# Attention softmax on a fused VectorE operation, with the division ahead of the transposes, and a reordered top-2 prologue

## The chip, the cores and the metric

One NeuronCore of one Trainium2 chip runs the whole program in one launch. The metric is device time in microseconds (us), median of several executions. Engine names are those of the profile: PE is TensorE, PEld its weight loads, DVE is VectorE, ACT is ScalarE, POOL is GpSimd, SP is SyncE, which here only issues DMAs.

## The reference, cut to what matters

Four residual stages over x of 4 x 256 tokens by 256: a token-chosen expert FFN, a routed FFN (top 4 of 16), an attention, and a top-2-of-8 expert FFN. The change touches the last two. "rms" below is the mean-square norm of each head with its weight.

```
# attention: 16 query heads, 4 key/value heads, head size 128; keys = 256 context + 256 own (causal)
q, k, k_ctx = rope(rms(h @ wq)), rope(rms(h @ wk)), rms(ctx @ wk_ctx)
scores = q @ concat(k_ctx, k).T / sqrt(128) + mask      # mask: own keys after the query are -inf
probs  = softmax(scores)                                # rows of 256 + 256 keys
x = x + (probs @ concat(v_ctx, v)) @ wo
# top-2 FFN
weights, selected = top_k(softmax(h @ gate_w + gate_b), 2); weights /= weights.sum()
comb[token, selected] = weights
x = x + sum_e comb[:, e] * (gelu(h @ w1[e] + b1[e]) @ w2[e] + b2[e])
```

## The kernel before, in words

Products are made in three passes of fp32r matmuls (`product`, lines 88 to 90): every operand is split in a high part, written by ACT (`..._hi`), and a low part, a subtraction on DVE (`..._lo`).

**Attention.** Work is cut into 16 groups g, one for each of the 4 key/value heads (kv) with each of the 4 batches (b). A group has 8 units n = 0 to 7: query head n // 2, query tile j = n % 2 of 128 rows. Even units have 384 keys, odd ones 512. The order is written by hand: each engine runs its own `step(g, b, n, kv)` for n = 0 to 7 in every group, then 11 more steps for what is left over. All engines run their queues in order, and semaphores join them. `ahead(work, g, b, n + 1)` does the work of a later unit in this step. In step n:

- PE: `scores` of unit n + 2 into bank j (in step 6 late), then what lies between (`turn_qk` at n = 0 and 4, `project` of group g + 2 at n = 2 and 6, `values`, `project_out` of the group before), then `turn_p`, the transposes of the probabilities of unit n. The mask is added to the scores by one more matmul in bf16 (line 1138), a 128 x 128 identity times a triangle of large negative numbers. Scores into a bank wait for `exp_done` of the unit two before.
- DVE: `pT_lo` of unit n - 1, `row_max` of unit n + 2 (line 1298, a reduction over the scores in PSUM), then what lies between: `qkT_lo`, `sum_squares`, `add_rope`, `v_lo`, `oT_lo`, and `add_out`.
- ACT: `exp` of unit n + 1. It is first a 1-column activation that makes the bias (row maximum times the norm factor r, line 1029), then the exponential from PSUM with r as its scale and the row sum as accumulator (line 1034). Then what lies between (`copy` of projections, `qkT_hi`, `v_hi`, `oT_hi`), and at the end `pT_hi` of unit n (line 1042).
- POOL: squares, rope products and the power that makes r.

`project_out` multiplies one head's output with its slice of wo into bank 7 (both query tiles), and `add_out` (line 1320) multiplies each tile by 1 / row sum and adds it to x, twice per head, before the next head may use the bank. One reciprocal of 128 x 8 per group (line 1311) makes the factors. In steps b = 1 and b = 2 the weights of the next kv head are split (lines 984, 989 on ACT; 1242, 1246 on DVE).

`copy(g + 2, 0)` on ACT at n = 3 waits until DVE has done `v_lo` of group g + 1 at n = 2 (its buffer is the same).

**Top-2 prologue.** DVE chooses two experts (`choose`), makes the two weights (`weights`), and computes where each pick goes (`places`). PE multiplies one-hot rows to get token numbers by slot (line 1736), transposes the combine matrix (line 1741), gets row weights (line 1745), and makes the sum of the b2 biases for 8 token tiles (line 1751, fp32 matmuls). DVE adds these to x (`add_b2`, line 1802), splits the first weights (`w_lo`, line 1777), and the first expert matmuls follow.

## Time and profile before

| | |
|---|---|
| median of 3 runs | 892.27 us (891.49 to 893.49) |
| the profiled execution | 893.72 us, its span 891.9 us |
| PE busy | 812.1 us, 91% of the span |
| PEld | 701.1 us, 79% |
| DVE | 714.3 us, 80% |
| ACT | 499.6 us, 56% |
| POOL | 350.8 us, 39% |
| mean granted clock of PE | 0.955 |

The span is what the profile shows; the time of an execution is slightly more. The attention's unit loop runs from about 272 us to 650 us, its leftover steps to 665 us, the top-2 prologue to 705 us, and the expert matmuls to the end. An engine's busy time is made of intervals that can overlap: the next instruction often starts before the interval of the one before is over, so costs in a queue are also read from start to start.

### The profile page before, as it was taken

To read this page: it belongs to the slowest core of one execution; us is meant where nothing else is said; L and a number is where in the kernel's file an instruction comes from. 1 tells how busy PE (TensorE), PEld (TensorE's weight loads), DVE (VectorE), ACT (ScalarE), POOL (GpSimd) and SP (SyncE) were. 2 spreads that over 40 slices of the span, in tenths; PEclk is the share of its full clock that TensorE was granted. 3 is DMA by queue.
4 is the path that set the end of the run, shared out by engine and by line. 5 is a ranking of instruction groups with operands and counts; after the bars stand their busy time and mean duration, and the time that the engine had idled before them with its cause. 6 is when DMAs were issued, how large, how long until landed. Compare 5 with 4: busy or idle time off the path is not lost. (4 is left out here: it accounts for less than half of the span.)

```text
span 891.9 us, 15859 instructions
## 1 busy us (share of the span) xinstructions
PE 812.1 (91%) x5183; PEld 701.1 (79%) x5183; DVE 714.3 (80%) x1456; ACT 499.6 (56%) x1079; POOL 350.8 (39%) x404
## 2 busy tenths in 40 slices
PE   4898999999667999999999999999975899999995
PEld 3676788888555888888888888887753799999995
DVE  5775798887896898889888998898776488888882
ACT  2112433223136786778776777777623387777772
POOL 2101122122345665466554565554010344455423
PEclk9998999999889999999999999999985699999998
DMA  6001011110100010001000100000024678799832
GB/s 225 1 0 36 19 53 37 52 53 18 47 1 1 25 48 1 1 16 34 25 1 1 41 3 1 1 1 1 1 70 168 205 231 225 176 263 232 218 61 25
DMA packets 24248, 58.37 MB, mean 65 GB/s; under 512 B 5160, under 2 KB 11696, under 8 KB 23664
## 3 DMA queue, kind: packets, MB, share of 16 engines
q1 hardware_dynamic: 18128, 48.56, 17.0%
q0 software_dynamic: 5760, 7.87, 5.6%
q10 hardware_dynamic: 288, 1.05, 0.4%
q8 instruction: 38, 0.62, 0.3%
q14 instruction: 34, 0.28, 0.1%
HBM read 51.43 MB, written 6.03 MB: 64 GB/s over the span
## 5 line engine op out<-in xcount | busy, mean ns | idle before, releaser
L1042 ACT ACTIVATE PT_hi<-bank 128x384 fp32r<-128x384 f32 (+1 forms) x128 | 69.8, 545 | 85.2 <-PE bank L1147 85.1
L1034 ACT ACTIVATE probs<-bank,exp_bias,r 128x384 f32<-128x384 f32 (+1 forms) x128 | 92.9, 726 | 4.2
L1298 DVE TENSOR_REDUCE negmax<-bank 128x1 f32<-128x384 f32 (+1 forms) x128 | 78.8, 616 | 10.6 <-PE bank L1138 10.4
L1581 POOL DMA_INDIRECT out_x<-d_y_rows,d_scatter_index x30 | 50.8, 1693 | 90.8 <-DVE d_y_rows L1796 86.2
L1305 DVE TENSOR_TENSOR PT_lo<-bank,PT_hi 128x384 fp32r<-128x384 f32 (+1 forms) x128 | 78.9, 616 | 9.3 <-ACT PT_hi L1042 9.3
L1777 DVE TENSOR_TENSOR d_w_lo<-d_w_raw,d_w_hi 128x1024 fp32r<-128x1024 f32 x60 | 73.4, 1225 | 7.3 <-ACT d_w_hi L1610 6.7
L957 POOL TENSOR_TENSOR r<-means,c_minus_half 128x6 f32<-128x6 f32 x32 | 46.0, 1436 | 69.2 <-DVE means L1262 69.2
L88 PE MATMUL bank<-d_hT_of_slot_hi,d_w_lo 128*128 128x256 f32 x240 | 69.4, 289 | 2.7 <-DVE d_hT_of_slot_lo L1787 2.7
L948 POOL TENSOR_TENSOR squares<-q_rows 128x512 f32<-128x512 f32 x32 | 33.3, 1042 | 97.4 <-ACT kv_rows L999 96.5
L1147 PE MATMUL bank<-ident,probs 128*128 128x128 f32 x448 | 70.3, 274 | 0.8 <-DVE PT_lo L1305 0.8
L89 PE MATMUL bank<-d_hT_of_slot_lo,d_w_hi 128*128 128x256 f32 x240 | 68.3, 284 | 0.0
L90 PE MATMUL bank<-d_hT_of_slot_hi,d_w_hi 128*128 128x256 f32 x240 | 68.1, 284 | 0.0
L89 PE MATMUL bank<-d_w_lo,d_aT_hi 128*128 128x256 f32 x240 | 67.1, 280 | 0.0
L90 PE MATMUL bank<-d_w_hi,d_aT_hi 128*128 128x256 f32 x240 | 67.0, 279 | 0.0
L88 PE MATMUL bank<-d_w_hi,d_aT_lo 128*128 128x256 f32 x240 | 67.0, 279 | 0.0
L88 PE MATMUL bank<-kT_hi,qT_lo 128*128 128x384 f32 (+1 forms) x128 | 55.2, 432 | 12.7 <-ACT probs L1034 12.3
L1320 DVE SCALAR_TENSOR_TENSOR x<-bank,exp_rtotal,x 128x256 f32<-128x256 f32 x128 | 55.6, 476 | 11.2 <-PE bank L90 11.2
L1782 DVE TENSOR_TENSOR d_aT_lo<-d_gelu,d_aT_hi 128x512 fp32r<-128x512 f32 x60 | 41.4, 690 | 22.4 <-ACT d_aT_hi L1627 22.2
L717 DVE SCALAR_TENSOR_TENSOR x<-bank,b_comb_of_expert,x 128x256 f32<-128x256 f32 x136 | 56.3, 476 | 3.1 <-PE bank L90 1.3
L1147 PEld LDWEIGHTS bank<-ident,probs 128*128 128x128 f32 x448 | 52.7, 141 | 7.6 <-issue 1.0
L88 PE MATMUL bank<-hT_hi,b_w_lo 128*128 128x512 f32 x136 | 55.1, 405 | 3.7 <-PEq L267 2.8
L90 PE MATMUL bank<-hT_hi,b_w_hi 128*128 128x512 f32 x136 | 54.4, 400 | 0.0
(269 smaller groups left out, 2800.4 us busy)
## 6 DMA issues: line engine op xcount, KB each, us to landing
d_w_raw<-in_wd SPq DMA_DIRECT2D x60, 512.0 KB, 5.1
b_w_raw<-in_wb SPq DMA_DIRECT2D x17, 384.0 KB, 3.1
c_w_raw<-in_wqkv SPq DMA_DIRECT2D x4, 1024.0 KB, 4.9
c_wo_raw<-in_wo SPq DMA_DIRECT2D x4, 512.0 KB, 3.7
ctxT_raw<-in_ctxT ACTq DMA_DIRECT2D x2, 512.0 KB, 6.9
x<-in_x SPq DMA_DIRECT2D x2, 512.0 KB, 7.2
h_rows<-h SPq DMA_DIRECT2D x2, 512.0 KB, 5.6
out_x<-x SPq DMA_DIRECT2D x1, 1024.0 KB, 8.3
```

The lines of the kernel that those rows point to most:

```text
L88: pe.matmul(out, ll, rh, start=first, stop=False, skip_group_check=shared)
L89: pe.matmul(out, lh, rl, start=False, stop=False, skip_group_check=shared)
L90: return pe.matmul(out, lh, rh, start=False, stop=last, skip_group_check=shared)
L717: v.scalar_tensor_tensor(x[:, t, :], y, mine[:, slot, t:t + 1], x[:, t, :], ALU.mult, ALU.add).then_inc(added, 1)
L1034: act.activation(probs[:, slot, 0:keys], banks[slot][:, 0:keys], ACT.Exp, bias=bias[:, slot:slot + 1], scale=r[:, b % 4, n % 2, n // 2:n / ...
L1042: act.activation(PT[0][:, n // 4, 0:kt, n // 2 % 2, j * P:j * P + P], banks[2 + j][:, 0:kt * P].rearrange("p (k n) -> p k n", k=kt), ACT.C ...
L1147: ins = pe.transpose(banks[2 + j][:, k * P:k * P + P], probs[:, j, k * P:k * P + P], ident[:])
L1298: v.tensor_reduce(negmax[:, slot:slot + 1], banks[slot][:, 0:keys], AX_X, ALU.max, negate=True).then_inc(s["negmax_done"], 1)
L1305: v.tensor_tensor(PT[1][at], banks[2 + j][:, 0:kt * P].rearrange("p (k n) -> p k n", k=kt), f32(PT[0][at]), ALU.subtract).then_inc(s["pT_l ...
L1320: v.scalar_tensor_tensor(x[:, t, :], banks[7][:, j * D:j * D + D], rtotal[:, g % 2, n:n + 1], x[:, t, :], ALU.mult, ALU.add).then_inc(s["o ...
L1581: p.indirect_dma_start(out=out, in_=y[:, i % 2, t, :], in_offset=None, compute_op=ALU.add, out_offset=bass.IndirectOffsetOnAxis(ap=scatter ...
L1777: v.tensor_tensor(w[1][:, q % RING], raw[:, q % RING], f32(w[0][:, q % RING]), ALU.subtract).then_inc(s["w_lo"], 1)
```

## The change

- `scores` has no mask matmul. DVE's `row_max` is one fused operation: (scores + mask) x r for each element, written to SBUF as `minus_scores`, with its minimum over the row as `minus_highest`. The sign is turned in the rope constants (scale -SCALE), and the mask is a constant of 128 x 512 in SBUF. Scores wait now for `highest_done`, not `exp_done`. Row maxima are double buffered and wait for `exp_done` of the unit two before.
- `exp` on ACT reads `minus_scores` from SBUF with scale -1 and bias `minus_highest`; the 1-column bias activation is gone.
- New `row_sum` on DVE: a reciprocal of 128 x 1 for each unit, n + 1 in step n, between `pT_lo` and `row_max`. New `divide` on ACT: probabilities times that reciprocal, before `pT_hi` of the step. `turn_p` waits for `probs_ready`.
- `project_out` runs over heads 0 and 1 (half 0), then 2 and 3 (half 1), for query tile j, and all heads accumulate in bank 7. `add_out` is one addition of 128 x 512 for each group, at n = 2.
- Top-2 prologue: `combined` before `places`; splitting the pick weights moves into `place_weights`; on PE the transposes of the combine matrix and the first quarter of the b2 sums stand before the token matmuls; ACT copies the transposed combine matrix before its weight splits.

```diff
@@ attention, scalar
-                act.activation(bias[:, slot:slot + 1], negmax[:, slot:slot + 1], ACT.Copy,
-                               scale=r[:, b % 4, n % 2, n // 2:n // 2 + 1]).then_inc(s["bias_ready"], 1)
-                act.wait_ge(s["bias_ready"], u + 1)
+                act.wait_ge(s["highest_done"], u + 1)
                 at_least(act, s["p_turned"], u - 1)
-                at_least(act, s["rtotal_done"], g - 1)
-                act.activation(probs[:, slot, 0:keys], banks[slot][:, 0:keys], ACT.Exp,
-                               bias=bias[:, slot:slot + 1], scale=r[:, b % 4, n % 2, n // 2:n // 2 + 1],
-                               accum_out=total[:, g % 2, n:n + 1]).then_inc(s["exp_done"], 1)
+                at_least(act, s["probs_ready"], u - 1)
+                act.activation(probs[:, slot, 0:keys], minus_scores[:, slot, 0:keys], ACT.Exp,
+                               bias=minus_highest[:, slot:slot + 1], scale=-1.0,
+                               accum_out=total[:, slot:slot + 1]).then_inc(s["exp_done"], 1)
+
+            def divide(g, b, n):
+                u, slot, keys = g * UNITS + n, n % 2, keys_of(n % 2)
+                act.wait_ge(s["rtotal_done"], u + 1)
+                act.activation(probs[:, slot, 0:keys], probs[:, slot, 0:keys], ACT.Copy,
+                               scale=rtotal[:, slot:slot + 1]).then_inc(s["probs_ready"], 1)
@@ attention, tensor
-                at_least(pe, s["exp_done"], u - 1)
+                at_least(pe, s["highest_done"], u - 1)
                 out = banks[j]
                 product(pe, out[:, 0:keys], both(qT, ALL, b % 2, h, slice(j * P, j * P + P)),
-                        both(kT, ALL, b % 2, slice(0, keys)), True, False, shared=True)
-                pe.matmul(out[:, keys - P:keys], ident16[:], above16[:], start=False, stop=True,
-                          skip_group_check=True).then_inc(s["scores_ready"], 1)
+                        both(kT, ALL, b % 2, slice(0, keys))).then_inc(s["scores_ready"], 1)
@@ tensor, step
                 if n == 3 and lies(g - 1):
-                    project_out(g - 1, before, 0)
-                if n == 5 and lies(g - 1):
-                    project_out(g - 1, before, 1)
+                    project_out(g - 1, before, 0, 0)
+                if n == 4 and lies(g - 1):
+                    project_out(g - 1, before, 1, 0)
@@ attention, vector
-                v.tensor_reduce(negmax[:, slot:slot + 1], banks[slot][:, 0:keys], AX_X, ALU.max,
-                                negate=True).then_inc(s["negmax_done"], 1)
+                at_least(v, s["exp_done"], u - 1)
+                v.tensor_tensor_reduce(minus_scores[:, slot, 0:keys], banks[slot][:, 0:keys],
+                                       weights.above[:, KEYS - keys:], r[:, b % 4, n % 2, n // 2:n // 2 + 1],
+                                       MASKED, ALU.add, ALU.min,
+                                       minus_highest[:, slot:slot + 1]).then_inc(s["highest_done"], 1)
+            def row_sum(g, b, n):
+                u, slot = g * UNITS + n, n % 2
+                v.wait_ge(s["exp_done"], u + 1)
+                at_least(v, s["probs_ready"], u - 1)
+                v.reciprocal(rtotal[:, slot:slot + 1], total[:, slot:slot + 1]).then_inc(s["rtotal_done"], 1)
+
+            def add_out(g, b):
+                v.wait_ge(s["out_done"], g + 1)
+                at_least(v, s["out_added"], g)
+                at = slice(2 * (b % B), 2 * (b % B) + 2)
+                v.tensor_tensor(x[:, at, :], banks[7][:].rearrange("p (j d) -> p j d", j=2), x[:, at, :],
+                                ALU.add).then_inc(s["out_added"], 1)
@@ top-2, vector
             weights()
+            combined()
             places()
-            combined()
+            place_weights()
             row_tokens()
-            place_weights()
+            add_b2(0)
             w_lo(0)
             w_lo(1)
             row_weights()
-            for i in range(4):
+            for i in range(1, 4):
                 add_b2(i)
```

The queue of DVE in a steady group, steps 2 to 4, before. Names are the tiles: out <- in.

```order
L1311 RECIPROCAL exp_rtotal<-exp_total 128x8 [waits c_exp_done]
L1320 SCALAR_TENSOR_TENSOR x<-bank,exp_rtotal,x 128x256 [waits c_out_added,c_rtotal_done,c_out_done]
L1320 SCALAR_TENSOR_TENSOR x<-bank,exp_rtotal,x 128x256
L1305 TENSOR_TENSOR PT_lo<-bank,PT_hi 128x4x128 [waits c_pT_hi]
L1298 TENSOR_REDUCE negmax<-bank 128x1 [waits c_bias_ready,c_scores_ready]
L1271 TENSOR_TENSOR qk<-rope_cos,rope_sin 128x640 [waits c_qk_turned,c_r_ready,c_roped]
L1272 SCALAR_TENSOR_TENSOR qk<-kv_rows,r,headnorm 128x128
L1276 TENSOR_SCALAR qk<-qk,r 128x128 [waits c_rope_added,c_vector_own]
L1251 TENSOR_TENSOR V_lo<-kv_rows,V_hi 128x2x128 [waits c_v_hi] x2
```

The same place after:

```order
L1307 TENSOR_TENSOR PT_lo<-bank,PT_hi 128x4x128 [waits c_pT_hi]
L1314 RECIPROCAL exp_rtotal<-exp_total 128x1 [waits c_probs_ready,c_exp_done]
L1298 ISA minus_scores,minus_highest<-bank,above,r 128x384 [waits c_exp_done,c_scores_ready]
L1298 ISA minus_highest 128x1
L1320 TENSOR_TENSOR x<-bank,x 128x512 [waits c_out_done]
L1269 TENSOR_TENSOR qk<-rope_cos,rope_sin 128x640 [waits c_qk_turned,c_r_ready,c_roped]
L1270 SCALAR_TENSOR_TENSOR qk<-kv_rows,r,headnorm 128x128
L1274 TENSOR_SCALAR qk<-qk,r 128x128 [waits c_rope_added,c_vector_own]
L1249 TENSOR_TENSOR V_lo<-kv_rows,V_hi 128x2x128 [waits c_v_hi] x2
```

Each unit now has a reciprocal that waits for ACT's exponential, and the fused operation is two instructions, the second one writing the row's minimum. The two additions per head are gone from the queue; one of 512 columns per group stands in step 2.

ACT's queue at steps 3 and 4 of a group, before (`PT_hi` of unit 2 to `PT_hi` of unit 4):

```order
L1042 ACTIVATE PT_hi<-bank 128x3x128 [waits c_pv_done,c_p_turned]
L1029 ACTIVATE exp_bias<-negmax,r 128x1 [waits c_negmax_done]
L1034 ACTIVATE probs,exp_total<-bank,exp_bias,r 128x384 [waits c_p_turned,c_bias_ready]
L998 ACTIVATE q_rows<-bank 128x512 [waits c_qk_ready,c_v_lo,c_roped,c_projected]
L999 ACTIVATE kv_rows<-bank 128x512
L1042 ACTIVATE PT_hi<-bank 128x4x128 [waits c_pv_done,c_p_turned]
L1029 ACTIVATE exp_bias<-negmax,r 128x1 [waits c_negmax_done]
L1034 ACTIVATE probs,exp_total<-bank,exp_bias,r 128x512 [waits c_p_turned,c_bias_ready]
L1020 ACTIVATE OT_hi<-bank 128x512 [waits c_pv_done]
```

And after:

```order
L1036 ACTIVATE PT_hi<-bank 128x3x128 [waits c_pv_done,c_p_turned]
L1022 ACTIVATE probs,exp_total<-minus_scores,minus_highest 128x384 [waits c_probs_ready,c_p_turned,c_highest_done]
L991 ACTIVATE q_rows<-bank 128x512 [waits c_qk_ready,c_v_lo,c_roped,c_projected]
L992 ACTIVATE kv_rows<-bank 128x512
L1029 ACTIVATE probs<-probs,exp_rtotal 128x384 [waits c_rtotal_done]
L1036 ACTIVATE PT_hi<-bank 128x4x128 [waits c_pv_done,c_p_turned]
L1022 ACTIVATE probs,exp_total<-minus_scores,minus_highest 128x512 [waits c_probs_ready,c_p_turned,c_highest_done]
L1013 ACTIVATE OT_hi<-bank 128x512 [waits c_pv_done]
L1029 ACTIVATE probs<-probs,exp_rtotal 128x512 [waits c_rtotal_done]
```

The 1-column bias is gone from in front of each exponential, and a full-width division stands between `copy` or `OT_hi` and `PT_hi`.

PE's queue in the top-2 prologue, as a difference:

```order
-L1736 MATMUL bank<-d_tile_token,d_row_hit 128x30 [waits d_placed]
-L1736 MATMUL bank<-d_tile_token,d_row_hit 128x30 x7
-L1741 MATMUL bank<-ident,d_combine 8x128 [waits d_combine_ready]
-L1741 MATMUL bank<-ident,d_combine 8x128 x7
-L1745 MATMUL bank<-d_tile_weight,d_row_hit 128x60 [waits d_placed]
-L1745 MATMUL bank<-d_tile_weight,d_row_hit 128x60 x15
-L1751 MATMUL bank<-d_b,gate_logitsT 128x256 [waits d_combineT_copied] x8
...
+L1739 MATMUL bank<-ident,d_combine 8x128 [waits d_combine_ready]
+L1739 MATMUL bank<-ident,d_combine 8x128 x7
+L1717 MATMUL bank<-d_b,gate_logitsT 128x256 [waits d_combineT_copied] x2
+L1745 MATMUL bank<-d_tile_token,d_row_hit 128x30 [waits d_placed]
```

The eight transposes and two of the eight bias matmuls now stand ahead of the token matmuls.

## Rows read from the trace of the kernel before

**Rows 1.** Busy time in 350 to 400 us: PE, PEld, DVE, ACT, POOL; then granted clock.

```profile
350.00:400.00 50.00, 49.27 (x321) 41.29 (x320) 43.40 (x89) 35.52 (x90) 27.48 (x37) 1.00 0.01 1
```

**Rows 2.** Waits in 330 to 640 us: total us, times, longest.

```profile
PEld bank L88 <- ACT probs L1034: 13.0, 29, 1.1
```

**Rows 3.** Timeline of PE, one mark that recurs every group: start, length.

```profile
375.49 0.36 PE L88 MATMUL bank<-c_w_hi,ctxT_lo 128*128 128x256 f32 x1
...
399.87 0.36 PE L88 MATMUL bank<-c_w_hi,ctxT_lo 128*128 128x256 f32 x1
```

**Rows 4.** Timeline of PE around two mask matmuls (L1138).

```profile
402.06 0.23 PE L1138 MATMUL bank<-above_bf,ident_bf 128*128 128x128 bf16 x1
...
402.30 0.28 PE L89 MATMUL bank<-PT_lo,V_hi 128*128 128x256 f32 x1
402.41 0.28 PE L90 MATMUL bank<-PT_hi,V_hi 128*128 128x256 f32 x1
...
403.59 0.42 PE L88 MATMUL bank<-kT_hi,qT_lo 128*128 128x384 f32 x1
...
404.20 0.23 PE L1138 MATMUL bank<-above_bf,ident_bf 128*128 128x128 bf16 x1
404.27 0.50 PE L1147 MATMUL bank<-ident,probs 128*128 128x128 f32 x3
...
407.26 0.40 PE L88 MATMUL bank<-PT_hi,V_lo 128*128 128x512 f32 x1
```

**Rows 5.** Timeline of ACT behind the transposes of unit 3.

```profile
402.87 0.60 ACT L998 ACTIVATE q_rows<-bank 128x512 f32<-128x512 f32 x1 [0.64 <-DVE V_lo L1251]
...
403.87 0.60 ACT L1042 ACTIVATE PT_hi<-bank 128x512 fp32r<-128x512 f32 x1
404.37 0.28 ACT L1029 ACTIVATE exp_bias<-negmax,r 128x1 f32<-128x1 f32 x1
404.68 0.78 ACT L1034 ACTIVATE probs<-bank,exp_bias,r 128x512 f32<-128x512 f32 x1
...
405.45 0.59 ACT L1020 ACTIVATE OT_hi<-bank 128x512 fp32r<-128x512 f32 x1
```

**Rows 6.** Timeline of DVE, a weight split and the start of `V_lo`.

```profile
397.97 1.22 DVE L1246 TENSOR_TENSOR c_wo_lo<-c_wo_raw,c_wo_hi 128x1024 fp32r<-128x1024 f32 x1
...
402.34 0.75 DVE L1251 TENSOR_TENSOR V_lo<-kv_rows,V_hi 128x256 fp32r<-128x256 f32 x2
```

**Rows 7.** DVE by shape: busy us, mean ns of one, then idle before.

```profile
L1298 DVE TENSOR_REDUCE negmax<-bank 128x1 f32<-128x512 f32 x64 | 43.7, 683 | 2.5 <-PE bank L1138 2.3
...
L1285 DVE TENSOR_TENSOR kT_lo<-bank,kT_hi 128x256 fp32r<-128x256 f32 x32 | 13.2, 414 | 0.0
...
L1311 DVE RECIPROCAL exp_rtotal<-exp_total 128x8 f32<-128x8 f32 x16 | 3.2, 199 | 0.0
...
L1330 DVE SCALAR_TENSOR_TENSOR cosw_q<-cos,headnorm 128x256 f32<-128x256 f32 x1 | 0.4, 417 | 0.0
```

**Rows 8.** The page's group of `add_out`, the same columns.

```profile
L1320 DVE SCALAR_TENSOR_TENSOR x<-bank,exp_rtotal,x 128x256 f32<-128x256 f32 x128 | 55.6, 476 | 11.2 <-PE bank L90 11.2
```

**Rows 9.** Timeline of the attention's end, ACT and DVE.

```profile
656.26 0.60 ACT L1020 ACTIVATE OT_hi<-bank 128x512 fp32r<-128x512 f32 x1 [3.33 <-PE bank L90]
...
663.68 0.87 DVE L1320 SCALAR_TENSOR_TENSOR x<-bank,exp_rtotal,x 128x256 f32<-128x256 f32 x2 [1.74 <-PE bank L90]
```

**Rows 10.** The chain that ended last, 688 to 705 us: start, length, what.

```profile
688.41 1.71 PE bank L1741 x8
690.12 3.58 PE bank L1745 x16
693.70 7.13 PE bank L1751 x16
...
700.85 0.69 DVE x L1802
```

**Rows 11.** Timeline of PE, the first token matmuls and the idle before.

```profile
684.82 3.60 PE L1736 MATMUL bank<-d_tile_token,d_row_hit 128*128 128x30 f32 x16 [5.47 <-DVE d_row_hit L1884]
```

More of the change, by code:

```diff
@@ L54 @@
 LN_EPS = 1e-5
-MASKED = -float(2 ** 100)
+MASKED = float(2 ** 100)
 class Count:
@@ L1055, in _ @@
             exp(0, 0, 0)
+            divide(0, 0, 0)
             def step(g, b, n, kv):
@@ L1082, in step @@
                         split_hi(kv + 1, 0)
+                ahead(divide, g, b, n + 1)
                 if lies(g):
@@ L1380, in step @@
                         split_wo_lo(kv)
-                if n == 1 and lies(g - 1):
-                    row_sums(g - 1)
                 if n == 2:
+                    if lies(g - 2):
+                        add_out(g - 2, b - 2)
                     if lies(g + 1):
@@ L1652, in _ @@
                 act.activation(logitsT[:, half], banks[6 + half][0:ED, :], ACT.Copy).then_inc(s["combineT_copied"], 1)
-            split_w(2)
-            split_w(3)
+            for q in range(4):
+                split_w(q)
             turn_hi(0)
@@ L1716, in turn_logits, with sum_b2 @@
                 ins.then_inc(s["route_matmuls"], 1)
+            def sum_b2(i):
+                for t in (2 * i, 2 * i + 1):
+                    pe.wait_ge(s["combineT_copied"], t // HT + 1)
+                    ins = pe.matmul(banks[2 + i][:, t % 2 * D:t % 2 * D + D],
+                                    logitsT[:, t // HT, t % HT * P:t % HT * P + P], start.b2[:],
+                                    start=t % 2 == 0, stop=t % 2 == 1, skip_group_check=True)
+                ins.then_inc(s["route_matmuls"], 1)
             pe.wait_ge(s["gw_lo"], 1)
@@ L1732, in _ @@
                       skip_group_check=True).then_inc(s["route_matmuls"], 1)
+            pe.wait_ge(s["combine_ready"], 1)
+            for t in range(TILES):
+                ins = pe.transpose(banks[6 + t // HT][0:ED, t % HT * P:t % HT * P + P], combine[:, t, :], ident[:])
+            ins.then_inc(s["route_matmuls"], 1)
+            sum_b2(0)
             for u in range(PICKS):
@@ L1748, in _ @@
             ins.then_inc(s["route_matmuls"], 1)
[L1749 to L1755 removed]
+            for i in range(1, 4):
+                sum_b2(i)
             turn(0)
@@ L1897, in place_weights @@
             def place_weights():
+                own.tick(v.tensor_copy(weight_hi[:], weight[:]))
+                own.settle(v)
+                own.tick(v.tensor_copy(values[:, :, 0], f32(weight_hi[:])))
+                own.tick(v.tensor_tensor(values[:, :, 1], weight[:], f32(weight_hi[:]), ALU.subtract))
+                own.settle(v)
                 wide = [P, PICKS, 2, ROWS]
@@ L1947, in _ @@
             row_weights()
-            for i in range(4):
+            for i in range(1, 4):
                 add_b2(i)
```

112 lines of the change are left out of this document (38 added, 74 removed).

## The prediction

> **What bounds the kernel now.** I read first the table of busy time by stretches. In the middle of the attention PE is busy 49.27 of 50 us at full granted clock, DVE 43.40 and ACT 35.52 [rows 1]. So PE sets the pace, and what PE does or waits for is worth its full time there. One group takes 24.38 us, from one mark to the next [rows 3]. Next I read who waits for whom in 330 to 640 us. PE's weight loads at the head of `scores` waited 13.0 us in 29 waits for ACT's exponential to free the bank [rows 2]. That is 13.0 x 24.4 / 310 = 1.0 us a group, about 2.3 waits of 0.45 us. They fall after the steps in which PE has least to do (n = 0 and 4). Last the timelines, for what stands in a row at these places, at the attention's end and in the top-2 prologue.
>
> **What PE no longer does or waits for.** A mask matmul is short, but it costs more than its slot. From the mask at 402.06 to the second matmul behind it, at 402.30, 0.24 us pass, and a 256-column matmul alone takes 0.11 (402.30 to 402.41), so it costs 0.13 there. Where transposes follow, it costs 0.07 (404.20 to 404.27) [rows 4]. Matmuls follow in 5 of 8 units, transposes in 3 (steps 0, 4 and 6): 5 x 0.13 + 3 x 0.07 = 0.86 us a group. With the wait for the bank gone too, since DVE's fused operation frees the bank before the exponential has begun, up to 0.86 + 1.0 = 1.9 us a group are to be had.
>
> **What takes their place.** PE reaches `values` at n = 1 and 5 sooner, and `values` needs `OT_lo` of the group before (bank 6). I follow that chain from the start of PE's first matmul after the transposes of unit 3, as time 0 (403.59 in [rows 4]). ACT's `PT_hi` starts at 0.28 and the next ACT operation 0.50 later, at 0.78 [rows 5]. The exponential now starts there, 0.31 sooner, the bias being gone. From its start to that of `OT_hi` 0.77 pass, so its row sum lies ready by about 1.65. DVE's reciprocal, 0.20 at most [rows 7], ends at about 1.9. The fused operation of 384 columns comes next. The trace has none, so its price is bounded from rows. A reduction of 512 columns takes 0.68 and a subtraction of 256 takes 0.41, so 384 columns are 0.55 [rows 7]. A per-partition factor read from SBUF adds 0.06 (0.476 against 0.414 at 256 columns) [rows 7, 8]. The second instruction, which writes the minimum, adds from nothing to 0.20 (the reciprocal, also a few columns). I take 0.10, as small operations overlap, in all 0.71, with a low end of 0.55 and a high end of 0.81. It ends at 2.6, `OT_lo` (0.68 as any 512 columns) at about 3.2. PE arrives at 407.26 - 403.59 = 3.67 before [rows 4], less the 0.45 wait and two masks (0.20): 3.0. So a new wait of 0.2 us stands in each half of a group.
>
> In the half of n = 2 to 5 a second chain comes to it. `copy` (1.0 us from start to `PT_hi`) waits for `V_lo`, and before, `PT_hi` starts right behind it, at 0.28, with no slack [rows 5]. That group has the wo split, 1.22 us on DVE, ahead of `V_lo` [rows 6]; others have about 1.1 us of slack. Now `divide` stands between `copy` and `PT_hi`. ACT at 512 columns takes 0.50 from start to start as a copy, 0.77 as the exponential [rows 5]; with 384 columns I take 0.5. PE comes 0.7 sooner by then, and DVE is later by some 0.1 (three fused operations at +0.16, three reciprocals, a wait for the exponential, the 512-column add; minus one pair of additions, 0.87 [rows 9], and the waits it had). 1.1 - 0.5 - 0.7 - 0.1 = -0.2: another 0.2 us. In groups with a weight split (b = 1 and 2; 7 of the 14 groups that have projections) the slack is 1.1 less, so their loss is 1.3.
>
> A rule of the Trainium skill bears on the second instruction: "VectorE: DVE Perf Modes", section on two Vector instructions with no wait between them, says that an operation that also writes its accumulator is two instructions, which the order of the changed kernel agrees with. "Vector Engine (DVE) Microarchitecture Reference", section 5.2, states about 75 ns fixed cost per instruction; with it for the 0.10 the estimate would gain a few tenths of a us in all.
>
> **The sum.** Ordinary groups: 1.9 - 0.2 - 0.4 = 1.3 us each, 7 of them: 9.1. Groups with a split: 0.2 each, 7 of them: 1.4. The last two groups have no projections and gain their masks: 2 x 0.86 = 1.7. *The attention's end:* each head's product waits for the additions of the head before, and the last pair ends at 663.68 + 0.87 = 664.55 [rows 9]. Now heads 0 and 1 run while ACT makes `OT_hi` (656.26 + 0.60), DVE's `OT_lo` ends at 657.55, twelve matmuls of 0.12 follow, and one 0.69 addition: 659.75. That is 4.8. *Top-2 prologue:* PE is busy without a gap from 684.82 to 700.85 [rows 10, 11], and the first expert matmuls wait for what DVE does after the last b2 sum. Eight transposes (1.71) and a quarter of the b2 sums (7.13 / 4 = 1.78) move into the 5.47 us in which PE waits for `places` [rows 10, 11]: 3.5. On DVE `combined` goes in ahead of `places` and three small operations of like length go out, so `places` doesn't move; `place_weights` (about 2 us) lies beside the 3.6 us of token matmuls. If the cover is too short, the 1.78 comes back. *Start of the unit loop:* the first unit's chain is longer by reciprocal and division, less the bias: -0.4, once. The larger mask table is loaded long before. DVE's other edit, one add for eight per group, is already in the walk; ACT's extra division, 8 x 0.5 less 8 x 0.31 a group, lies in its idle time (35.52 of 50 busy) except on the chain above.
>
> 9.1 + 1.4 + 1.7 + 4.8 + 3.5 - 0.4 = 20.1. The profiled execution took 893.7 us, so it would take 873.6; it lies 1.4 above the median of the runs (892.3), so the predicted median is 872.2.
>
> **Rivals.**
> *No new wait in the attention.* If the fused operation costs no more than the reduction and DVE catches up, the 14 groups gain 1.9 each, 26.6 instead of 10.5: 856. For it: DVE sheds eight additions a group, 8 x 0.43 = 3.4 us. Against it: the walk's chains are serial, whatever DVE's total.
> *The attention's groups gain nothing.* At the high ends (0.20 for the minimum, 0.77 for the division) ordinary groups lose another 0.4 to 0.7 in each half and split groups more; end and prologue alone are left, with the last groups: 892.3 - 9.6 = 883.
> *Slower: the fused operation runs at half rate and DVE becomes the bound.* It adds 0.47 us a unit (448 columns at 0.135 / 128) to DVE. DVE has 43.40 / 50 x 24.4 = 21.2 us busy a group; minus 3.8 for the additions, plus 0.7 for the one, 8 x 0.13 reciprocals net of overlap, 8 x 0.16, 8 x 0.47, and 8 waits of 0.2 for the exponential: 25.8, against 24.4 now. 1.4 x 14 = 20 lost, 9.6 won: 902. It decides from about 0.4 us per unit over my price. Against it: an operation with two fp32 sources takes 0.417 at 256 columns, and one with a source in PSUM 0.414 [rows 7], so reading two sources halves nothing.
> The microarchitecture page of the Trainium skill, section 7, says that the scalar-tensor-tensor shape with two non-bf16 SBUF sources halves throughput. The row of 0.417 doesn't bear that out, and here one source is PSUM; by that rule it would be this rival's 902.
> *The change does nothing to the pace.* The exponential's wait might only move to the division. Against it: at n = 1 the division is ready two us before its transposes are due. It would leave the last rival but one, 883.
>
> **How the numbers follow.** Forecast case (864 to 880): 0.60. No new wait (below 864): 0.13. Groups gain nothing (880 to 890): 0.15. Slower: 0.09. Close to no change (890 to 894): 0.03. The range 860 to 886 holds the forecast, half of the first rival and most of the second: 0.8. Two tenths of a per cent, 1.8 us, is what can be told from no change: faster 0.88, same 0.03, slower 0.09.
>
> **What the new profile would show.** The group's mark every 23.1 us in ordinary groups and near 24.2 with a split; no wait of `scores` for the exponential, but waits of `values` for `OT_lo`; the fused operation at 0.74 us with 512 columns, both instructions together 0.84; the last addition 4.8 us closer to the last unit, and no transposes between the token and the row weight matmuls. I am wrong if the fused operation is far from its price, if ACT's division makes `PT_hi` late in every step, or if `OT_lo` isn't what `values` waits for.

## The result, and the profile after

The changed kernel takes 868.5 us (median of 4 runs, 866.64 to 869.01) against 891.9 for the kernel before (4 runs, 891.34 to 893.49): 0.9731 of the time, 95% interval 0.9711 to 0.9751. Timed again on another chip the ratio was 0.9704 (0.9688 to 0.9720). The forecast was 872.2, in a range of 860 to 886.

The profiled execution took 866.64 us with a span of 864.8. It is the quickest of its runs, and the one profiled before (893.72 us) was slower than the four of its own, so the spans lie 27.1 us apart where the medians lie 23.4. What follows splits the 27.1.

First the busy time in the middle of the attention (PE, PEld, DVE, ACT, POOL, then granted clock):

```profile
350.00:400.00 50.00, 49.24 (x318) 43.69 (x317) 42.59 (x109) 42.19 (x96) 29.96 (x40) 1.00 0.04 12
```

Against [rows 1] PE is as busy as before, DVE a little less in spite of the dearer operation, and ACT has risen from 35.52 to 42.19 by the divisions, less the bias operations. PE still sets the pace of most groups, yet three engines are now within 15% of each other. The mark of [rows 3] in the new timeline of PE:

```profile
346.07 0.36 PE L88 MATMUL bank<-c_w_hi,ctxT_lo 128*128 128x256 f32 x1
...
369.09 0.36 PE L88 MATMUL bank<-c_w_hi,ctxT_lo 128*128 128x256 f32 x1
...
392.11 0.36 PE L88 MATMUL bank<-c_w_hi,ctxT_lo 128*128 128x256 f32 x1
...
404.57 0.36 PE L88 MATMUL bank<-c_w_hi,ctxT_lo 128*128 128x256 f32 x1
```

An ordinary group takes 23.02 us, two halves of 11.5 (n = 2 to 6 and 6 to 2), where it took 24.4. The half from 392.11 to 404.57, ahead of which wo is split, takes 12.46. Before, the same half took 12.17 (399.87 to 412.04), so it has become 0.29 longer; the half behind it took 12.46 and takes 12.17. The same mark in every kernel gives the lengths of half-groups that most verdicts below rest on.

The waits in 320 to 620 us (total us, times, longest):

```profile
PEld bank L88 <- ACT PT_hi L1036: 9.9, 13, 1.2
...
PE bank L88 <- ACT PT_hi L1036: 4.8, 7, 0.8
...
PE bank L88 <- DVE OT_lo L1288: 0.3, 2, 0.2
```

`scores` waits for the exponential no longer [rows 2]. What that wait cost PE shows in the timeline at the 512-key scores of unit 7. Before, then after:

```profile
380.77 0.27 PE L1126 MATMUL bank<-ident,qk 128*128 128x128 f32 x1
381.22 0.50 PE L88 MATMUL bank<-kT_hi,qT_lo 128*128 128x512 f32 x1 [0.18 <-ACT probs L1034]
```

```profile
374.89 0.27 PE L1122 MATMUL bank<-ident,qk 128*128 128x128 f32 x1
374.92 0.48 PE L88 MATMUL bank<-kT_hi,qT_lo 128*128 128x512 f32 x1
```

From start to start that is 0.45 and now 0.03. At the scores of unit 3, behind three transposes, it is 0.67 (392.72 to 393.39) and now 0.24 (385.49 to 385.73). Together 0.85 us a group. `values` now waits, and the view names `PT_hi` for most of it, `OT_lo` for little. DVE's and ACT's operations by shape (busy us, mean ns):

```profile
L1298 DVE CUSTOM_DVE_ANT_0 minus_scores<-bank,above,r 128x512 f32<-128x512 f32 x64 | 47.5, 742 | 0.3 <-issue 0.3
L1022 ACT ACTIVATE probs<-minus_scores,minus_highest 128x512 f32<-128x512 f32 x64 | 46.4, 725 | 0.0
L1029 ACT ACTIVATE probs<-probs,exp_rtotal 128x512 f32<-128x512 f32 x64 | 46.3, 724 | 22.2 <-DVE exp_rtotal L1314 22.2
```

The timeline of all engines in an ordinary half, from PE's scores of unit 6:

```profile
349.68 0.42 PE L88 MATMUL bank<-kT_hi,qT_lo 128*128 128x384 f32 x1
...
349.96 0.60 ACT L1036 ACTIVATE PT_hi<-bank 128x512 fp32r<-128x512 f32 x1
...
351.29 0.17 DVE L1314 RECIPROCAL exp_rtotal<-exp_total 128x1 f32<-128x1 f32 x1
...
351.41 0.62 DVE L1298 CUSTOM_DVE_ANT_0 minus_scores<-bank,above,r 128x384 f32<-128x384 f32 x1
...
351.95 0.08 DVE L1298 DVE_READ_ACCUMULATOR2_ANT minus_highest<- 128x1 f32 x1
351.95 0.69 DVE L1288 TENSOR_TENSOR OT_lo<-bank,OT_hi 128x512 fp32r<-128x512 f32 x1
...
352.79 0.47 PE L88 MATMUL bank<-PT_hi,V_lo 128*128 128x512 f32 x1
```

This is the prediction's walk: `PT_hi` at 0.28, `OT_lo` done at 2.96 (3.2 foretold), `values` at 3.11. The fused operation takes 0.54 from start to start at 384 columns, 0.71 foretold. Its second instruction costs nothing: `OT_lo` starts at the same 351.95. PE stands still about 0.1 us ahead of `values`, here and in the other half (364.30), by the start times of the matmuls. The Trainium skill, "VectorE: DVE Perf Modes", section on two Vector instructions with no wait between them, tells of this second instruction; the trace agrees that it is there, with a record of 0.08 us.

The same place in the half with the wo split:

```profile
395.48 0.60 ACT L991 ACTIVATE q_rows<-bank 128x512 f32<-128x512 f32 x1 [1.16 <-DVE V_lo L1249]
395.72 0.42 PE L88 MATMUL bank<-kT_hi,qT_lo 128*128 128x384 f32 x1
...
396.96 0.60 ACT L1036 ACTIVATE PT_hi<-bank 128x512 fp32r<-128x512 f32 x1
...
398.95 0.69 DVE L1288 TENSOR_TENSOR OT_lo<-bank,OT_hi 128x512 fp32r<-128x512 f32 x1
399.23 0.51 ACT L1036 ACTIVATE PT_hi<-bank 128x384 fp32r<-128x384 f32 x1
...
399.78 0.48 PE L88 MATMUL bank<-PT_hi,V_lo 128*128 128x512 f32 x1 [0.76 <-ACT PT_hi L1036]
```

`PT_hi` starts 1.24 after PE instead of 0.28, behind V_lo, `copy` and the division, and everything after it slips. The `PT_hi` that the view names (399.23) is of unit 4, which `values` at n = 5 doesn't need (units 0 to 3 are enough); its record ends 0.04 before `values` starts. What `values` does need ends last with `OT_lo`, at 399.64.

The unit loop's start. Before, then after:

```profile
268.96 0.29 ACT L1029 ACTIVATE exp_bias<-negmax,r 128x1 f32<-128x1 f32 x1 [2.43 <-DVE negmax L1298]
269.28 1.28 ACT L1034 ACT_TABLE_LOAD   x1
...
271.39 0.67 PE L88 MATMUL bank<-kT_hi,qT_lo 128*128 128x384 f32 x1 [4.25 <-ACT probs L1034]
```

```profile
267.06 1.28 ACT L1022 ACT_TABLE_LOAD   x1
...
267.89 0.45 PE L88 MATMUL bank<-kT_hi,qT_lo 128*128 128x384 f32 x1 [0.73 <-DVE minus_highest L1298]
```

The exponential's table load stands in front of its activation but not behind that activation's wait. Before, the bias operation stood ahead of it and waited for DVE; now the load runs at 267.06, while DVE still works. ("ScalarE: Activation LUTs" of the Trainium skill, section "What ACT_TABLE_LOAD costs", gives 1283 ns for the load itself; the trace has 1.28.) PE's third `scores` starts 3.5 us sooner, and at 2.4 GHz: its matmuls stand 0.17 to 0.29 apart, those before 0.32 to 0.46, at 1.2 GHz.

Part of this is not the change's doing. Ahead of the first row maximum stands the last of the rotary work on DVE, the same in both kernels. Before, with POOL's row beside it, then after:

```profile
266.66 1.19 DVE L1272 SCALAR_TENSOR_TENSOR qk<-kv_rows,r,headnorm 128x128 f32<-128x128 f32 x1
266.66 1.04 POOL L948 TENSOR_TENSOR squares<-q_rows 128x512 f32<-128x512 f32 x1 [0.84 <-issue]
```

```profile
266.64 0.35 DVE L1270 SCALAR_TENSOR_TENSOR qk<-kv_rows,r,headnorm 128x128 f32<-128x128 f32 x1
...
267.18 1.04 POOL L941 TENSOR_TENSOR squares<-q_rows 128x512 f32<-128x512 f32 x1 [1.37 <-issue]
```

The operation takes 1.19 where POOL's starts with it, and 0.35 where that starts 0.54 later; the one behind it takes 0.52 and 0.29. Which of the two happens is not bound to the kernel: with the changed softmax the long form stands in bias_and_wait (1.21) and ot_lo_first (1.22), the short one in after_again and scores_wait_exp (0.35). That POOL is the cause is not shown by a run of its own.

The end of the attention and the prologue, PE with one DVE row:

```profile
643.32 0.69 DVE L1320 TENSOR_TENSOR x<-bank,x 128x512 f32<-128x512 f32 x1 [1.84 <-PE bank L90]
```

```profile
644.48 0.39 PE L88 MATMUL bank<-hT_hi,gate_split_lo 128*8 128x512 f32 x1 [1.20 <-PEq L843]
644.71 0.40 PE L89 MATMUL bank<-hT_lo,gate_split_hi 128*8 128x512 f32 x1
...
655.48 1.87 PE L1739 MATMUL bank<-ident,d_combine 128*8 128x128 f32 x8
658.02 2.07 PE L1717 MATMUL bank<-d_b,gate_logitsT 8*128 8x256 f32 x4 [0.68 <-ACT gate_logitsT L1648]
660.81 3.59 PE L1745 MATMUL bank<-d_tile_token,d_row_hit 128*128 128x30 f32 x16 [0.72 <-DVE d_row_hit L1880]
```

The transposes and the first b2 sums stand ahead of the token matmuls, in a wait that was 5.47 us [rows 11] and of which 0.72 is left. The first logits matmuls stand 0.23 us apart. Before, the same ones stood 0.43 apart, from 665.03 on. Where the 27.1 us come from:

| stretch | before | after | gain | foretold |
|---|---|---|---|---|
| up to the mark of group 1 | 302.14 | 298.21 | 3.9 | -0.4 |
| that mark to the last one | 305.41 | 295.16 | 10.25 | 10.5 |
| last mark to the first logits matmul | 57.48 | 51.11 | 6.4 | 6.5 |
| logits to the first expert matmul | 39.53 | 32.51 | 7.0 | 3.5 |
| first expert matmul to the end | 187.34 | 187.81 | -0.5 | 0 |

### The profile page after: what moved, and what is told of

Same layout as the page of the kernel before. It is cut to its first block and busy times, and to the rows that moved or that the text cites. A ratio compares the mean times of both kernels' runs of the same rounds, so it can differ in the third digit from the quotient of the medians.

```text
span 864.8 us, 15760 instructions
## 1 busy us (share of the span) xinstructions
PE 793.0 (92%) x5055; PEld 704.0 (81%) x5055; DVE 693.8 (80%) x1584; ACT 527.0 (61%) x1077; POOL 351.2 (41%) x404
## 5 line engine op out<-in xcount | busy, mean ns | idle before, releaser
L1029 ACT ACTIVATE probs<-probs,exp_rtotal 128x384 f32<-128x384 f32 (+1 forms) x128 | 86.4, 675 | 25.3 <-DVE exp_rtotal L1314 25.3
L1298 DVE CUSTOM_DVE_ANT_0 minus_scores<-bank,above,r 128x384 f32<-128x384 f32 (+1 forms) x128 | 86.7, 678 | 10.1 <-issue 7.2
L1022 ACT ACTIVATE probs<-minus_scores,minus_highest 128x384 f32<-128x384 f32 (+1 forms) x128 | 85.9, 671 | 0.0
L88 PE MATMUL bank<-PT_hi,V_lo 128*128 128x512 f32 (+1 forms) x128 | 50.9, 398 | 7.8 <-ACT PT_hi L1036 7.2
```

What stands on the lines that cost most here:

```text
L88: pe.matmul(out, ll, rh, start=first, stop=False, skip_group_check=shared)
L1022: act.activation(probs[:, slot, 0:keys], minus_scores[:, slot, 0:keys], ACT.Exp, bias=minus_highest[:, slot:slot + 1], scale=-1.0, accum_o ...
L1029: act.activation(probs[:, slot, 0:keys], probs[:, slot, 0:keys], ACT.Copy, scale=rtotal[:, slot:slot + 1]).then_inc(s["probs_ready"], 1)
L1298: v.tensor_tensor_reduce(minus_scores[:, slot, 0:keys], banks[slot][:, 0:keys], weights.above[:, KEYS - keys:], r[:, b % 4, n % 2, n // 2: ...
```

## Experiments

Each kernel was timed beside runs of the kernel before on its own chip, so times are compared by the ratio (the changed kernel: 0.9731, 0.9704). "Loop" is from the first mark to the last.

| kernel | us | ratio, interval | loop us |
|---|---|---|---|
| before | 891.9 | 1 | 344.5 |
| changed | 868.5 | 0.9731, 0.9711 to 0.9751 | 330.4 |
| prologue_alone | 889.1 | 0.9967, 0.9947 to 0.9986 | 343.5 |
| scores_wait_exp | 868.6 | 0.9732, 0.9702 to 0.9763 | 331.2 |
| mask_matmul | 872.9 | 0.9779, 0.9743 to 0.9815 | 334.8 |
| add_per_head | 874.0 | 0.9808, 0.9769 to 0.9848 | 332.7 |
| bias_and_wait | 880.2 | 0.9854, 0.9825 to 0.9884 | 341.0 |
| fused_twice | 918.1 | 1.0276, 1.0238 to 1.0313 | 373.8 |
| add_later | 885.7 | 0.9908, 0.9876 to 0.9941 | 343.7 |
| fill | 866.6 | 0.9693, 0.9664 to 0.9723 | 330.3 |
| after_again | 867.6 | 0.9704, 0.9688 to 0.9720 | 330.4 |
| ot_lo_first | 872.7 | 0.9760, 0.9743 to 0.9776 | 335.5 |
| ot_lo_and_add | 884.4 | 0.9896, 0.9879 to 0.9912 | 343.8 |
| all_three | 882.2 | 0.9877, 0.9848 to 0.9905 | 342.7 |

**The prologue by itself.** The edit is the second half of the diff in the section on the change, put into the kernel before.

> The kernel before with the reordered top-2 prologue alone; attention is untouched. Theory A: of the 7.0 us by which the stretch from the first logits matmul to the first expert matmul became shorter (39.7 to 32.7), the reordering itself gives the 3.5 us of the prediction (d_row_hit to the first expert matmul 21.0 to 17.5 us), and the rest belongs to the end of attention, after which the logits matmuls now run at full clock. Then this kernel takes about 888.4 us against 891.9, and its logits matmuls still stand 0.43 us apart. Theory B: the reordering gives all 7.0: about 884.9 us, with logits matmuls at 0.23 us or a shorter wait in front of the hit matrix.

Theory A. The time falls by 2.5 us, with an interval of 1.2 to 4.7. Logits to first expert matmul takes 35.70 us, 3.8 less than before (the last part of it, from the first token matmul, 16.19 against 19.74), and the logits matmuls still stand 0.43 apart. The other 3.2 us come with the new attention. The start of the loop takes 15.61 us here up to the second mark, where it took 16.57, although the attention is the same: that much can differ between two executions.

**The bank's release.**

```diff
-                at_least(pe, s["highest_done"], u - 1)
+                at_least(pe, s["exp_done"], u - 1)
```

> The changed kernel, but the matmuls of scores wait again for the exponential of the unit two before them, although it no longer reads their bank. Theory A: the bank's earlier release is worth little in the loop by now, since the exponential starts about 0.3 us sooner than before and waits of 0.45 us (29 of them, 13.0 us in 300 us) shrink to some 0.1: about 0.25 us a group, 3.5 in all, and at the start of the loop the third scores matmul waits for the first exponential, about 1.3 us: 873 us against 868.5, with the wait of scores for the exponential back in the list. Theory B: that release is the larger part of what each group gained (1.0 of 1.35 us): about 882 us. Theory C: no cost at all, 868.5.

Theory C, but for the loop's start. Ordinary half-groups stay at 11.50 to 11.53; the first stretch of the loop, up to the second mark, takes 13.63 instead of 12.91, the whole loop 0.8 us more. So that PE waits for another event isn't what gained in the loop.

**The mask matmul.**

```diff
-                        both(kT, ALL, b % 2, slice(0, keys))).then_inc(s["scores_ready"], 1)
+                        both(kT, ALL, b % 2, slice(0, keys)), True, False, shared=True)
+                pe.matmul(out[:, keys - P:keys], nothing16[:], nothing16[:], start=False, stop=True,
+                          skip_group_check=True).then_inc(s["scores_ready"], 1)
```

> The changed kernel with one 128-column bf16 matmul of zeros added behind the scores of every unit, where the mask's matmul stood. Theory A: TensorE sets the pace of a group, so the matmul costs what it takes there: 0.13 us in five units and 0.07 in three, 0.86 a group, 13.8 us in 16 groups: about 882.3 us. Theory B: the groups wait on ScalarE and VectorE for a good part, which hides the matmul: less than 7 us more, under 875.5.

Nearer B. Ordinary half-groups take 11.79, 0.28 more, which is 0.07 us for each of four matmuls; the three halves that splits lengthen take 12.37, 12.16 and 12.27, where they take 12.46, 12.17 and 12.17 in the changed kernel. PE's busy time in 350 to 400 us is 50.00 of 50. In an ordinary half the matmul costs 0.07 us on average, and next to nothing where another engine sets the pace: 4.5 us in the loop, not 13.8.

**The additions head by head**, as the kernel before has them, with `add_out` as a plain addition:

```diff
-                for h in range(2 * half, 2 * half + 2):
+                at_least(pe, s["out_added"], (g * REP + h) * 2)
+                for j in range(2):
...
+                if n in (3, 5, 7) and lies(g - 1):
+                    add_out(g - 1, b - 1, (n - 3) // 2)
```

> The changed kernel with the output product and its additions head by head again: eight additions of 256 columns a group on VectorE, each head's two products waiting for the additions of the head before. Theory A: the three waits of about 1 us between the last heads come back, and with them the drop of the granted clock before the logits matmuls, which stand 0.43 us apart again: 3 us plus 3.4 us at the end, and in the loop about 2 us more of VectorE a group, which fits into its idle time: about 875 us. Theory B: the clock at the logits has nothing to do with these waits: 3 us at the end alone, about 871.5 us, with logits matmuls 0.23 us apart. Theory C: the additions' place in VectorE's queue is what the ordinary half-group gained from: its 11.5 us go back towards 12 and the time is 880 or more.

Theory A in time, not in all its parts. Ordinary half-groups keep 11.5, so the eight additions don't lengthen them. From the last mark to the logits 56.24 us pass, 5.1 more than in the changed kernel. In the timeline of PE:

```profile
644.30 0.39 PE L88 MATMUL bank<-c_wo_hi,OT_lo 128*128 128x256 f32 x1 [0.85 <-DVE x L1317]
...
646.21 0.36 PE L88 MATMUL bank<-c_wo_hi,OT_lo 128*128 128x256 f32 x1 [0.94 <-DVE x L1317]
...
648.00 0.39 PE L88 MATMUL bank<-c_wo_hi,OT_lo 128*128 128x256 f32 x1 [0.85 <-DVE x L1317]
...
650.24 0.40 PE L88 MATMUL bank<-hT_hi,gate_split_lo 128*8 128x512 f32 x1 [1.27 <-PEq L843]
...
655.57 0.59 PE L88 MATMUL bank<-hT_hi,gate_split_lo 128*8 128x512 f32 x1 [1.67 <-DVE hT_lo L193]
```

The three waits are back, and the clock falls earlier than in the changed kernel: the second half of the logits (655.57) is at 1.2 GHz, the first not yet. Logits to first expert matmul takes 33.91 us, 1.4 more, not the 3.4 that I had expected. In the kernel before both halves are at 1.2 GHz.

**The bias operation and the wait together.**

```diff
+                act.activation(bias[:, slot:slot + 1], minus_highest[:, slot:slot + 1],
+                               ACT.Copy).then_inc(s["bias_ready"], 1)
+                act.wait_ge(s["bias_ready"], u + 1)
```

> The changed kernel with two things of the old one: a one-column activation on ScalarE ahead of each exponential (it copies the row minimum, as the old one scaled it, 0.31 us from start to start), and the wait of scores for the exponential of the unit two before. The wait alone cost nothing. Theory A: what the old groups lost there was the exponential's lateness, so with the 0.31 us back the wait shows again: of the 0.68 us that a half-group gained, 0.28 was the mask and 0.40 this; ordinary half-groups go from 11.51 towards 11.9, about 8 to 11 us in all, 877 to 880 us. Theory B: the 0.40 us came from elsewhere (the additions, the order on VectorE), and half-groups stay at 11.5: within 2 us of 868.5.

Theory A, with a different spread. The wait of `scores` is back in 320 to 620 us:

```profile
PEld bank L88 <- ACT probs L1026: 8.1, 20, 0.7
```

Ordinary halves go to 11.74 to 11.78 (not 11.9), lengthened ones by 0.1 to 0.5, and the loop's first stretch from 12.91 to 16.04 (16.57 before). There the load is behind the bias operation again:

```profile
267.58 0.20 ACT L1021 ACTIVATE exp_bias<-minus_highest 128x1 f32<-128x1 f32 x1 [2.44 <-DVE minus_highest L1302]
267.80 1.28 ACT L1026 ACT_TABLE_LOAD   x1
```

The loop is 10.6 us longer. With the mask's 4.5 that is 15.1, where the change gained 14.2 in the loop. The totals agree, the places don't: an ordinary group loses 0.5 us here and 0.57 with the mask, 1.1 of the 1.35 that it gained, while the halves behind the wo split become longer than they ever were before (12.92 against 12.17). Of the two waits of `scores` only the one at unit 3 is back (0.60 from 389.74 to 390.34).

For the start the fair comparison is ot_lo_first, further below, which differs in nothing up to there but has the same long rotary operation (1.22 and 1.21): the first two stretches take 25.40 us there and 28.01 here. So bias operation and wait are worth 2.6 us at the start, and the long rotary operations 1.0 (25.40 against 24.41 in the changed kernel). The bias operation without the wait was not tried.

**The fused operation twice.**

```diff
-                v.tensor_tensor_reduce(minus_scores[:, slot, 0:keys], banks[slot][:, 0:keys],
+                for ready in ("first_done", "highest_done"):
+                    v.tensor_tensor_reduce(minus_scores[:, slot, 0:keys], banks[slot][:, 0:keys],
...
+                    v.wait_ge(s["first_done"], u + 1)
```

> The changed kernel with the fused operation done twice for each unit, the second time over the first's result: VectorE has 0.62 to 0.76 us more a unit, 5.5 a group. This tries the price of the slower rival. Theory A: VectorE is busy 19.6 of 23.0 us in an ordinary group, so 25.1 us of work become the bound: at least 2 us a group more, and with the waits that stand in its order now 895 to 905 us. Theory B: TensorE stays the bound and the row minimum only comes later: under 885 us.

Theory A, and dearer than it said: 918 us, slower than before by 2.8%. The second operation starts 0.66 us behind the first at 384 columns and 0.78 at 512, so it adds 0.72 a unit. Ordinary groups take 25.8 us. DVE is the busy one in 350 to 400 us:

```profile
350.00:400.00 50.00, 44.75 (x285) 39.35 (x284) 47.46 (x130) 37.77 (x87) 25.05 (x35) 1.00 0.01 1
```

**Mending the lengthened halves.** Three kernels move work within VectorE's queue. First the addition, one step later:

```diff
-                    if lies(g - 2):
-                        add_out(g - 2, b - 2)
...
                 ahead(row_sum, g, b, n + 1)
+                if n == 3 and lies(g - 2):
+                    add_out(g - 2, b - 2)
                 ahead(row_max, g, b, n + 2)
```

> The changed kernel with the addition of a group's output moved on VectorE from the step before the rotary sum and V_lo to the next step, between the reciprocal and the fused operation. Theory A: in the half-groups that weight splits lengthen, the operation that ends the wait is PT_hi, 0.96 us late because the division stands behind the copy of q_rows, the copy behind V_lo, and V_lo at the end of VectorE's queue. Moving 0.60 us out of that queue gives up to 0.6 us in each of seven such halves: 12.45 to 11.9 and 12.17 to 11.6, 864.3 us. Theory B, the prediction's own cause: OT_lo ends the wait of values, and since it stays where it was nothing changes, 868.5 us. Theory C: the output product of the next group now waits for the addition: over 870.

Theory C. The loop takes 13.3 us more. Every half from n = 2 to 6 has PE waiting for the addition, which lengthens ordinary ones from 11.52 to 12.54 (this kernel also has one leftover step more, for the last addition, and takes 4.9 us more from the last mark to the logits):

```profile
351.46 0.36 PE L88 MATMUL bank<-c_wo_hi,OT_lo 128*128 128x256 f32 x1 [0.81 <-DVE x L1320]
```

My reading of the timeline was wrong: I had set the moved addition against PE's place in a lengthened half, and in an ordinary one PE comes to the output product sooner.

Then `OT_lo` (with the changed kernel as it is run beside it, after_again):

```diff
+                if n in (0, 4) and lies(g - 1):
+                    oT_lo(g - 1, n // 4)
                 ahead(row_max, g, b, n + 2)
```

> The changed kernel as it is, on the chip on which the next three are timed, so that they have it beside them: 0.973 of the time before by every theory.

> The changed kernel with OT_lo ahead of the fused operation of the unit after next in VectorE's queue, at the steps 0 and 4 of each group. Theory A, the prediction's: OT_lo is what ends the wait of values; the row of waits names PT_hi only because PT_hi's record ends last, 0.04 us before. OT_lo starts 351.95 now and OT_hi is ready near 351.70, so values starts up to 0.25 us sooner: 0.1 us in an ordinary half-group, where TensorE is ready 0.1 us before, and 0.25 in the seven lengthened ones: 11.51 to 11.4, 12.45 to 12.2, some 4 us in all, 0.9685 of before. Theory B: PT_hi ends that wait: half-groups stay as they are, 0.973. Theory C: the fused operation comes 0.35 us later, the exponential behind it too, and the groups get longer: above 0.975.

A and C at once. Halves from n = 6 to 2 shorten from 11.50 to 11.33, so `OT_lo` does end the wait of `values` there. Halves from 2 to 6 lengthen, from 11.52 to 11.98, and with the wo split from 12.45 to 13.12. Their timeline:

```profile
341.74 0.69 DVE L1288 TENSOR_TENSOR OT_lo<-bank,OT_hi 128x512 fp32r<-128x512 f32 x1 [0.32 <-ACT OT_hi L1013]
...
349.64 0.76 DVE L1249 TENSOR_TENSOR V_lo<-kv_rows,V_hi 128x256 fp32r<-128x256 f32 x2
...
350.18 0.60 ACT L991 ACTIVATE q_rows<-bank 128x512 f32<-128x512 f32 x1 [1.16 <-DVE V_lo L1249]
```

DVE now idles 0.32 us in front of `OT_lo` with a ready fused operation behind it. It carries that on: V_lo starts 2.28 after the mark (347.36) where it was 1.70 (347.77 after 346.07), and the chain through `copy` and the division is late in every group. VectorE's queue has about as little room there as TensorE's.

> As ot_lo_first, and the addition of the group's output two places later on VectorE, right behind V_lo in the same step, where it was ahead of the rotary sum. The copy of q_rows then starts up to 0.6 us sooner; the division behind it waits for the reciprocal instead, which comes as late as before (0.05 us after V_lo's old end). Theory A: 0.3 us less lateness in the halves from step 2 to 6 of the groups after a weight split, 7 in all, so 2 us less than ot_lo_first: 0.966. Theory B: the output product of the next head waits for the addition, as in the kernel with the addition moved a whole step: more than ot_lo_first by 3 us or more, 0.972 or above.

Theory B: 12 us more than ot_lo_first, 8.2 of them in the loop and 3.3 behind its last mark; PE waits for the addition 12 times, 13.9 us in 320 to 620 us.

**The clock in the prologue.**

```diff
+            fill(8)
             pe.wait_ge(start.constants_ready, 3)
...
+            fill(3)
             sum_b2(0)
+            fill(3)
```

> The changed kernel with 14 matmuls of 512 columns in TensorE's waits of the top-2 prologue, into a bank that nobody reads: eight ahead of the hit matrix's matmuls, three ahead of the first sums of b2, three ahead of the token matmuls. Theory A: the granted clock fell to 1.2 GHz there because TensorE waited 2.0, 0.7 and 0.7 us, and stays at 2.4 GHz if it doesn't: the 16 token matmuls stand 0.11 us apart instead of 0.21 (1.8 us on the path to the gather), and the first 5 us of the expert matmuls run at full clock (2.5 us): 864.2 us. Theory B: the small matmuls of the prologue themselves let the clock fall: no gain, 868.5 to 869.5. Theory C: the gather behind the tokens isn't reached sooner: 2.5 us at most, 866.

> As ot_lo_and_add, with the 14 filling matmuls in the top-2 prologue as well, which gave 0.9693 against 0.9731. Where each keeps its part: 0.9 to 3 us less than ot_lo_and_add, 0.964. If the attention's two moves do nothing, 0.970.

For fill neither A nor B whole. Its timeline of PE:

```profile
658.39 1.12 PE L1717 MATMUL bank<-d_b,gate_logitsT 8*128 8x256 f32 x4
...
661.96 2.97 PE L1752 MATMUL bank<-d_tile_token,d_row_hit 128*128 128x30 f32 x16 [1.55 <-DVE d_row_hit L1887]
```

The clock stays at 2.4 GHz through the transposes and b2 sums (1.12 for four, 2.07 without the filling) but falls within the token matmuls of 30 columns, before which PE waits 1.55 for DVE. What got quicker only waits longer for `d_row_hit`. The first expert matmuls are still at 1.2 GHz. Logits to first expert matmul: 31.83 us against 32.46 in after_again, 0.6 less. The intervals of fill and of the changed kernel overlap. all_three missed both of its forecasts, since the two moves on VectorE cost more than filling can give: 0.9877. It is 2.2 us below ot_lo_and_add, with intervals that overlap, and 0.5 shorter in this stretch. I count filling as half a microsecond in the traces that timing doesn't show, and as no better version. None of these kernels beats the changed one beyond doubt.

## Why the prediction was right, step by step

- **Ordinary groups, 1.3 foretold, 1.35 measured.** The sum holds, its parts less so. The masks give 0.57 a group, not 0.86: the 0.13 read behind a matmul in [rows 4] was too much, 0.07 a unit is what putting a matmul back costs. The waits of `scores` gave 0.85 by the start times, where 1.0 was foretold from 13.0 us of waits of the weight loads. But the cause named for it, that the fused operation frees the bank before the exponential, isn't it: with the old wait back the groups keep their time. The exponential had been late. That the missing bias operation (0.31) and the shorter exponential (725 ns against 779) brought it forward is shown in part: with bias operation and wait both back, one of the two waits returns and an ordinary group loses 0.5. The masks' 0.57 and the 0.85, less the new waits of 0.2, are 1.2; some 0.15 stays open.
- **The new wait of `values` for `OT_lo`, 0.2 a half.** Right in place, about 0.1 to 0.17 in size. The cause is shown for the halves from 6 to 2 (ot_lo_first: 11.50 to 11.33). For those from 2 to 6 the same edit delays V_lo, so it says nothing of the cause there. The row of waits names another engine for it.
- **The second chain, 0.2 in ordinary and 1.3 more in split groups.** In ordinary ones it costs nothing (`PT_hi` at 0.28). Behind the wo split it makes `PT_hi` 0.96 later than in an ordinary half, and that half is 0.29 longer than before, while the next one is 0.29 shorter. Four groups take 94.2 us on average (93.9, 94.5 and 94.35) where they took 97.7: 3.5 gained, 3.0 foretold.
- **The attention's end, 4.8.** From the start of the last unit's transposes to the end of the last addition it was 649.36 to 664.55 and is 633.82 to 644.01: 5.0. The masks of the last two groups and the rest of this stretch give 1.4, where 1.7 was foretold.
- **Top-2 prologue, 3.5.** Right as a move: 3.55 behind the first token matmul, in both kernels that have it. The stretch gained 7.0, as the logits stage now runs at 2.4 GHz; that term, about 3.5, was left out of the sum without a reason. PE's waits for the head-by-head additions are in the trace of the kernel before, and behind the last of them its matmuls are at 1.2 GHz (0.58 us for a first one of 256 columns, 0.36 behind the wait before):

```profile
661.99 0.58 PE L88 MATMUL bank<-c_wo_hi,OT_lo 128*128 128x256 f32 x1 [0.97 <-DVE x L1320]
```

That the clock of the next stage could hang on such waits I didn't consider. It is only partly shown that it does: add_per_head has the three waits back and gives back 1.4 of the 3.2 us; what holds the other 1.8 stays open.
- **The start, -0.4 foretold, +3.9 measured.** The step that failed. It counted the first unit's chain by operations and left out the table load, 1.28 us, which the bias operation held back. Bias operation and wait are worth 2.6 us there (bias_and_wait against ot_lo_first), of which the wait alone makes 0.7 (scores_wait_exp). About 1.0 of the 3.9 is luck: the long rotary operations in the one execution of the kernel before that was profiled.
- **Slower, if the fused operation ran at half rate.** It takes 742 ns at 512 columns (0.74 foretold), so the condition didn't hold. Its price was too high: 0.47 us a unit was to make a group 25.8 us long, and fused_twice needs 0.72 a unit for that length. Taking 8 x 0.25 off again, my estimate is 23.8 us for the rival's case, no longer than the 24.4 of before. The scalar-tensor-tensor rule of the Trainium skill ("Vector Engine (DVE) Microarchitecture Reference", section 7) played no part: 742 ns is 0.06 over the reduction it replaced [rows 7].

The missed terms (+4.3 at the start, +3.5 in the prologue, -0.5 in the experts), less some 0.3 by which loop and attention's end fell short, make 7.0 us on top of the 20.1 foretold: 27.1 by the spans. By the medians it is 23.4, because the two profiled executions lay at opposite ends of their runs. So the forecast of 872.2 against 868.5 is right in its main sum, with a mask term too large, and too low in the two terms that it left out.

## What to carry to other kernels

Price an operation in front of a wait by what it holds back, table loads included, and at the end of a stage look at the granted clock that the next one gets. Before a stretch that runs once is credited to a change, see whether the same operations took the same time in another trace. When a wait vanishes, ask whether the event changed or only came sooner: putting the old event back with everything else new answers it with one line. A view that names a releaser only compares the ends of records; read from the code what the waiting instruction needs before moving anything for it, and follow the moved work to the busy half as well as to the waiting one.

## What the runs showed of the hardware

- The fused operation with a PSUM and an SBUF source, a per-partition factor and a minimum takes 742 ns at 512 columns and 613 at 384, 0.06 over a plain reduction. The instruction that writes its minimum has a record of 83 ns and delays the next by nothing.
- The exponential takes 725 ns from SBUF with a constant scale, and 779 from PSUM with a per-partition scale, at 512 columns; 617 and 672 at 384. Which of the two differences counts is not shown.
- A table load starts ahead of the wait of the activation that it serves: in ot_lo_first the load runs from 266.46 to 267.74, and the exponential behind it waits 1.14 us for `minus_highest` and starts at 268.88.
- A VectorE operation of 128 columns took 1.19 to 1.22 us where GpSimd started one of 512 columns at the same moment, and 0.35 where that came 0.5 us later.
- In fill TensorE's granted clock fell to 1.2 GHz among 16 matmuls of 30 columns (1.00 up to 663 us, 0.50 from 664 on), behind a wait of 1.55 us; from 654 to 660 us it had been busy for 5.5 of 6 us.
